# One side's H replicated by DMA instead of TensorE, H in fp32, and the spreads behind the first contraction of a layer

## What was changed

Side 1 of H for layers one and two of the loop (`h13_dram`) is stored to DRAM in fp32 and loaded replicated into `hrep`; TensorE spreads side 0 alone. H is made by fp32 matmuls, whose two row halves of TensorE take different rows of the batch, in two halves of a step's rows. The four spreads of a layer form one batch: that of the second layer stands behind the step's first contraction, that of the next step's first layer behind the fourth. GpSimd takes five of six units of side 1 whole, and the product `x2g`; VectorE takes all of side 0 and one unit of side 1, whose H ScalarE copies to PSUM. `x0rep` has two buffers. The diff, cut to its core:

```diff
...
-POOL_TILES = (3, 3, 4)
 BUFS = 3
-QUARTERS = 4
-QB = SIDE_B // QUARTERS
-GW = 3 * D + 2
+SLOTS = VGROUPS + 1
+HALVES = 2
+QB = SIDE_B // 2 // HALVES
+GW = 3 * D + 1
...
+POOL_UNITS = (0, 1, 2, 4, 5)
+SPREADS = 2 * SLOTS
+XREADS = 4
+COPIES = 3
...
+        spread_banks = [ps[:, b, :] for b in range(SLOTS)]
+        side1_bank = ps[:, 4, :]
+        acc = ps[:, 7, :]
+        H_BANKS, FIRST_BANKS = 5, 3
+        vt_banks = [ps[:, b, 0:CHUNK] for b in (4, 5, 6, 7, 5, 6)]
+        q_bank, y_bank = ps[:, 4, :], ps[:, 0, :]
...
+            def load_h(layer):
+                rows_ = h13_dram[layer * F:(layer + 1) * F, :]
+                src = rows_.rearrange("(v j) n -> v (j n)", v=V).unsqueeze(1).to_broadcast([V, U, VGROUPS * N])
+                sp.dma_start(hrep[0:K, layer * SLOTS:layer * SLOTS + VGROUPS, :].rearrange("p j n -> p (j n)"), src).then_inc(hrep_in[layer], 16)
+                src = rows_.unsqueeze(1).to_broadcast([F, EXTRA, N])
+                sp.dma_start(hrep[0:EXTRA * F, layer * SLOTS + VGROUPS, :], src).then_inc(hextra_in[layer], 16)
+            def store_h(m, buf):
+                sp.wait_ge(h_rest, halves_to(m, 1))
...
+                wait(sp, hrep_in[0], m * 16)
+                wait(sp, hextra_in[0], m * 16)
+                for layer in range(2):
+                    sp.dma_start(h13_dram[layer * F:(layer + 1) * F, :], hfull[REST:MH, buf, layer, :]).then_inc(h_stored, 16)
...
+                    sp.dma_start(h2_dram[:, side * N:(side + 1) * N], hfull[side * REST:side * REST + F, buf, 2, :]).then_inc(h_stored, 16)
+                sp.wait_ge(h_stored, (m + 1) * 64)
...
+                    sp.wait_ge(h_made, halves_to(n + 1, 0))
+                    load_x0t(n + 2, step.buf)
...
+                    load_x0(n + 1, 1 - step.buf)
+                    store_h(n + 1, 1 - step.buf)
+                    sp.wait_ge(pool_multiplied, pool_to(step, 2))
+                    sp.wait_ge(side1_copied, n * COPIES + 1)
+                    load_h(0)
+                    load_x0_extra(n + 1, 1 - step.buf)
+                    sp.wait_ge(multiplied, units_to(step, 5))
+                    sp.wait_ge(pool_multiplied, pool_to(step, 5))
+                    sp.wait_ge(extra_multiplied, n * XREADS + 4)
                     load_h2()
+                    load_h(1)
...
+            def make_h(c, bank, m, buf):
...
-                        last = nc.tensor.matmul(bank[0:MH, b * GW:(b + 1) * GW], x0split[:, buf, q * QB + b, 0:MH],
-                                                gwsplit[:, part, :], start=(part == 0), stop=(part == 1))
+                    for r in range(2):
+                        rows_ = slice(r * D, (r + 1) * D)
+                        last = nc.tensor.matmul(ps[0:MH, bank + r, b * GW:(b + 1) * GW], x0t_sb[rows_, buf, c * QB + b, :], gw_sb[rows_, :],
...
+            def next_h(c, m, buf):
+                pe.wait_ge(h_rest, m * HALVES + c)
+                make_h(c, H_BANKS, m, buf)
...
+            def spread_bank(buf, layer, b):
+                by = xsel[layer] if b == VGROUPS else vsel[layer][b]
+                nc.tensor.matmul(by_row(spread_banks[b][0:by.shape[1], :]), by[0:KH, :], hsplit[0:KH, buf, :, layer, :],
+                                 start=True, stop=True).then_inc(spread, 1)
...
+            def spread_b(step):
+                n = step.n
+                pe.wait_ge(multiplied, units_to(step, 2))
+                pe.wait_ge(extra_multiplied, n * XREADS + 1)
+                for b in range(SLOTS):
+                    spread_bank(step.buf, 1, b)
+            def spread_a_of_next(step):
+                n = step.n
+                pe.wait_ge(h_rest, halves_to(n + 1, 1))
+                pe.wait_ge(multiplied, units_to(step, 5))
+                pe.wait_ge(extra_multiplied, n * XREADS + 3)
+                for b in range(SLOTS):
+                    spread_bank(1 - step.buf, 0, b)
...
                 for i in range(TILES):
-                    if i == TILES - POOL_TILES[j]:
-                        pe.wait_ge(pool_multiplied, units_to(step, t))
                     for side in range(2):
                         last = nc.tensor.matmul(acc[side * O:(side + 1) * O, :], weights[0:k, j * TILES + i, :], prod[0:k, t % BUFS, side, i, :],
                                                 start=(j == 0 and i == 0), stop=False)
...
+                if step.has_next:
+                    next_h(1, n + 1, 1 - buf)
...
+                contract(step, 0)
...
+                contract(step, 1)
+                contract(step, 2)
+                if step.has_next2:
+                    next_h(0, n + 2, buf)
+                if step.first:
...
+                contract(step, 3)
+                if step.has_next:
+                    spread_a_of_next(step)
+                contract(step, 4)
+                contract(step, 5)
...
+            def heads(c, bank, m, buf):
+                act.wait_ge(h_made, halves_to(m, c))
+                made = h_in_banks(bank)
+                nc.scalar.copy(of_half(hsplit[0:F, buf, :, :, :].rearrange("h b l e -> h b (l e)"), c), made[0:F, :, :, 0:2 * D])
+                nc.scalar.activation(of_half(h3sum[0:MH, bass.ds(m * SIDE_B, SIDE_B)].unsqueeze(2), c)[:, :, :, 0],
+                                     made[0:MH, :, :, 3 * D], ACT.Identity, bias=gb3sum[0:MH, :]).then_inc(h_head, 1)
...
+            def copy_side1(slot, k):
+                nc.scalar.copy(side1_bank[0:k, :], hrep[0:k, slot, :]).then_inc(side1_copied, 1)
...
+            def copy_extra_a(n):
+                act.wait_ge(hextra_in[0], (n + 1) * 16)
+                wait(act, extra_multiplied, n * XREADS)
+                copy_side1(VGROUPS, KX[0])
...
+            def copy_first_b(step):
+                n = step.n
+                act.wait_ge(hrep_in[1], (n + 1) * 16)
+                act.wait_ge(extra_multiplied, n * XREADS + 2)
+                copy_side1(SLOTS, KB[0])
...
+            def rests(c, bank, m, buf):
+                dve.wait_ge(h_head, halves_to(m, c))
+                made = h_in_banks(bank)
+                split = hsplit[:, buf, :, :, :].rearrange("h b l e -> h b (l e)")
+                nc.vector.tensor_tensor(out=of_half(split[REST:MH, :, :], c), in0=made[0:F, :, :, 0:2 * D],
+                                        in1=of_half(split[0:F, :, :], c).bitcast(F32), op=ALU.subtract)
+                if c == 0:
+                    wait(dve, h_stored, (m - 1) * 64)
+                for r in range(2):
+                    out = hfull[:, buf, :, :].rearrange("h l (r c b e) -> h r c b l e", r=2, c=HALVES, e=D)[:, r, c, :, :, :]
+                    last = nc.vector.tensor_tensor(out=out, in0=made[0:MH, r, :, 0:3 * D].rearrange("h b (l e) -> h b l e", e=D),
+                                                   in1=gb_sb[0:MH, :].rearrange("h (l e) -> h l e", e=D).unsqueeze(1).to_broadcast([MH, QB, 3, D]),
+                                                   op=ALU.add)
+                last.then_inc(h_rest, 1)
...
-                last = nc.vector.tensor_tensor(out=prod[0:k, buf, 0, :, :], in0=ring[t][0][0:k, :].unsqueeze(1).to_broadcast([k, TILES, N]),
-                                               in1=x[:, :, 0:N], op=ALU.mult)
...
-                    last = nc.vector.tensor_tensor(out=prod[0:k, buf, 1, 0:own, :], in0=ring[t][1][0:k, :].unsqueeze(1).to_broadcast([k, own, N]),
-                                                   in1=x[:, 0:own, N:2 * N], op=ALU.mult)
-                last.then_inc(multiplied, 1)
+                x = x0rep[0:k, step.buf, 0:TILES, :] if layer == 0 else h2rep[0:k, 0:TILES, :]
+                if t not in POOL_UNITS:
+                    dve.wait_ge(side1_copied, n * COPIES + 2)
+                    nc.vector.tensor_tensor(out=prod[0:k, buf, 1, :, :], in0=side1_bank[0:k, :].unsqueeze(1).to_broadcast([k, TILES, N]),
+                                            in1=x[:, :, N:2 * N], op=ALU.mult).then_inc(side1_read, 1)
+                dve.wait_ge(spread, n * SPREADS + layer * SLOTS + j + 1)
+                nc.vector.tensor_tensor(out=prod[0:k, buf, 0, :, :], in0=spread_banks[j][0:k, :].unsqueeze(1).to_broadcast([k, TILES, N]),
+                                        in1=x[:, :, 0:N], op=ALU.mult).then_inc(multiplied, 1)
...
+            def run(step):
+                n, buf = step.n, step.buf
                 multiply(step, 0)
...
                 multiply(step, 1)
...
                 multiply(step, 2)
...
                 multiply_extra(step, 0)
...
+                if step.has_next:
+                    rests(1, H_BANKS, n + 1, 1 - buf)
                 multiply(step, 3)
                 multiply(step, 4)
...
+                if not step.first:
+                    sum_y(n - 1)
                 multiply(step, 5)
                 multiply_extra(step, 1)
...
+                if step.has_next2:
+                    rests(0, H_BANKS, n + 2, buf)
...
+            def multiply(step, t):
+                layer, j = unit(t)
```

(182 more changed lines are left out.)

346 lines of the change are left out of this document (94 added, 252 removed).

## The program it belongs to

```python
X = X0                                       # [512, 39, 64]
for gw, gb, cw, cb in layers:                # gw [64, 64], cw [64, 39, m]
    H = jnp.einsum('bhd,de->bhe', X0, gw) + gb
    Xn = jnp.einsum('bhd,bmd,ohm->bod', H, X, cw) + cb[None, :, None]
    pools.append(Xn.sum(axis=-1))
    X = Xn
return jnp.concatenate(pools, axis=-1) @ fcW.T + fcb
```

## Where the time went without the edit

| | |
|---|---|
| median time, three runs | 981.03 us |
| profiled execution, own time | 978.42 us |
| its span in the profile | 976.6 us |
| TensorE matmul busy | 944.7 us (97%) |
| VectorE busy | 792.4 us (81%) |
| GpSimd busy | 798.4 us (82%) |
| ScalarE busy | 287.0 us (29%) |
| DMA | 177.19 MB, mean 181 GB/s |
| share of TensorE in the chain that ended last | 93% |

### One profiled run, no edit

The page is one execution under the profiler, slowest core; times in us unless marked ns, Lnnn a source line. Parts: engine busy times, 40 slices in busy tenths (PEclk is TensorE's granted clock), DMA queues, the critical chain, the costliest instruction groups (busy, mean ns, idle before and its releaser), DMA issues.

```text
span 976.6 us, 13531 instructions
## 1 busy us (share of the span) xinstructions
PE 944.7 (97%) x4370; PEld 388.8 (40%) x4370; DVE 792.4 (81%) x913; ACT 287.0 (29%) x681; POOL 798.4 (82%) x237
## 2 busy tenths in 40 slices
PE   2979999999999999999999999999999999999997
PEld 1324444444444444444344444444444444444432
DVE  6368988888988888888888898888898888888884
ACT  3223322333332232232232332233333223223221
POOL 4558888889888889888888888888988888988884
PEclk9989999999999999999999999999999999999999
DMA  7534544544554544554554554454454454455340
GB/s 195 184 144 186 217 175 173 215 168 166 222 186 163 214 183 156 211 207 155 200 199 161 190 216 168 179 215 168 166 222 186 163 214 181 155 213 205 150 184 1
DMA packets 27313, 177.19 MB, mean 181 GB/s; under 512 B 4125, under 2 KB 4999, under 8 KB 19420
## 3 DMA queue, kind: packets, MB, share of 16 engines
q1 hardware_dynamic: 27300, 177.02, 48.8%
HBM read 171.49 MB, written 5.51 MB: 181 GB/s over the span
## 4 chain that ended last, share of the span: by engine, by line
PE 93%; DMA 2%; issue 1%; POOL 1%; POOLq 1%; SPq 1%; ACT 0%; DVE 0%
PE ps L349 68%; PE ps L331 10%; PE ps L355 6%; PE ps L318 5%; PE ps L336 4%; DMA cw_sb<-cw_dram 2%; POOL prod L713 1%; PE ps L366 1%; POOLq L76 1%; ACT hpool L471 0%; SPq L228 0%; SPq L277 0%; SPq L233 0%; DVE x2g L604 0%; DVE ysum L606 0%
## 5 line engine op out<-in xcount | busy, mean ns | idle before, releaser
L349 PE MATMUL ps<-prod,c 117*64 117x512 f32 (+1 forms) x3072 | 692.0, 599 | 7.1 <-POOL prod L713 7.1
L713 POOL TENSOR_TENSOR prod<-hpool,x0rep 117x1536 f32<-117x1536 f32 (+1 forms) x96 | 381.3, 3990 | 106.5 <-ACT hpool L471 99.7
L713 POOL TENSOR_TENSOR prod<-hpool,h2rep 126x1536 f32<-126x1536 f32 (+2 forms) x96 | 366.6, 3834 | 40.6 <-ACT hpool L471 40.6
L349 PEld LDWEIGHTS ps<-prod,c 117*64 117x64 f32 (+1 forms) x3072 | 216.1, 137 | 384.7 <-issue 363.6
L579 DVE TENSOR_TENSOR prod<-ps,x0rep 117x2048 f32<-117x2048 f32 x96 | 219.3, 2285 | 25.6 <-PE ps L331 24.8
L471 ACT COPY hpool<-ps 117x512 f32<-117x512 f32 x192 | 106.5, 588 | 453.0 <-PE ps L331 452.3
L579 DVE TENSOR_TENSOR prod<-ps,h2rep 117x2048 f32<-117x2048 f32 (+1 forms) x96 | 219.3, 2284 | 21.8 <-PE ps L331 21.8
L331 PE MATMUL ps<-hsplit,sel 104*117 104x512 f32 (+1 forms) x384 | 119.7, 421 | 5.8 <-DVE h2full L566 5.8
L560 DVE TENSOR_TENSOR hsplit<-ps,hsplit 39x256 fp32r<-39x256 f32 x256 | 108.2, 422 | 8.7 <-ACT h3sum L459 3.1
L597 DVE TENSOR_TENSOR prodx<-ps,h2rep 120x512 f32<-120x512 f32 x64 | 41.2, 686 | 80.2 <-PE ps L336 80.2
L456 ACT CAST hsplit<-ps 39x256 fp32r<-39x256 f32 x256 | 93.9, 367 | 8.2 <-POOL hsplit L696 3.7
(11 more groups left out here) (42 smaller groups left out, 221.4 us busy)
## 6 DMA issues: line engine op xcount, KB each, us to landing
h2rep<-h_scratch SPq DMA_DIRECT2D x32, 2016.0 KB
x0rep<-x0h_dram SPq DMA_DIRECT2D x32, 1872.0 KB
h2rep<-h_scratch SPq DMA_DIRECT2D x32, 480.0 KB
x0rep<-x0e_dram SPq DMA_DIRECT2D x32, 468.0 KB
x0t_sb<-x0t_dram SPq DMA_DIRECT2D x64, 156.0 KB, 9.0
h_scratch<-h2full SPq DMA_DIRECT2D x64, 78.0 KB
cw_sb<-cw_dram SPq DMA_DIRECT2D x1, 640.0 KB, 4.5
cw_sb<-cw_dram SPq DMA_DIRECT2D x1, 624.0 KB, 18.0
```

Of the source, the lines that this page charges most:

```text
L349: last = nc.tensor.matmul(acc[side * O:(side + 1) * O, :], weights[0:k, j * TILES + i, :], prod[0:k, t % BUFS, side, i, :], start=(j == 0 ...
L713: nc.gpsimd.tensor_tensor(out=prod[0:k, t % BUFS, 1, own, :], in0=hpool[0:k, t % VGROUPS, :].unsqueeze(1).to_broadcast([k, tiles, N]), in1 ...
```

## Timing with the edit

Run time went up by 3.6%.

The kernel with the change took 1014.78 us, median of four runs (1011.01 to 1019.23), beside 979.9 us for the kernel before in the same runs: a ratio of 1.0359, 95% interval 1.0311 to 1.0408. The forecast was 915 us. The profiled execution took 1011.01 us, its span is 1009.2 us.

What follows compares the result with a forecast made beforehand. TensorE was taken to bound the 29.05 us step; spreads save 2.2 us, 0.1 us is given back twice, leaving about 27.0. Over 32 steps that gains some 66 us: likeliest 915 us, range 890 to 950.

Steps and rivals of the forecast that it cites:

- TensorE's step falls to about 27.0 us: TensorE's steady step in the loop: from 29.05 us to about 27.0, a gain of 2.0 to 2.1 us.
- Halving the spreads: TensorE's blocks between contractions: sixteen spreads a step become eight, so eight times 0.28, or 2.2 us, leave TensorE.
- H at its old price: H on TensorE in fp32 by row halves: half the matmuls, several passes each, taken at today's 0.92 us per two quarters.
- the small wait for the eviction: Between a layer's last contraction and the next layer's first, H alone must cover the 0.69 us eviction: 0.1 us lost twice.
- GpSimd's load: GpSimd per step: five whole units of 4.57 to 5.04 us and product x1*t, about 24.5 us, some 2 us slack.
- VectorE's: VectorE's load per step: seven products of 2.28 us, four small ones and longer H work, about 23 us.
- The DMA engines, at about 0.7 of 27 us, fit: DMA engines get 1.9 MB more a step: busy 0.49 of 29.05 us becomes about 0.7 of 27.
- The strongest way to the other side: GpSimd's five units wait for side 1's H through DRAM; 3 us reach TensorE: 30 us steps, about 1012 us; slower 0.09.
- VectorE has read the old banks when the spreads are due: Spreads on TensorE are placed so that VectorE has read the old banks about when they are due; no size given.
- The start costs nothing: Before the first contraction: one more store and load, but the tables already hold TensorE there; no cost counted.

## Looking back

### Why the prediction was wrong, and where it was right

The main cause of the slowdown, as the runs showed it: in SyncE's queue the load of `x0rep`, the next step's replicated X0 (1.9 MB), stands in front of the store of H, and nothing behind it. Neither needs the other. The next loads of H (into `hrep`) must wait until that store has landed, and the next store until those loads have landed, so every step's transfers form one serial chain, 27 us of transfers and about 3 us of empty queue, which is longer than TensorE's 27.1 us. With `x0rep`'s load issued behind the store, before the wait for it, and nothing else altered, the kernel took 948.64 us instead of 1014.78, and was faster than the kernel before (980.59 us on that chip).

- *TensorE's step falls to about 27.0 us.* Right as far as TensorE's own work goes (27.05 us of the step of 30.4). Where the chain was broken (two slots in DRAM for H, and `x0rep`'s load behind the store), neighbouring steps took 27.2 us on average (504.81 to 613.51 us, four steps) and the kernel 929.99 us; with the loads of H cut to 64 elements a partition it took 920.67 us. Halving the spreads, H at its old price (0.90 us against 0.92) and the small wait for the eviction (0.20 us) all came as forecast, and so did GpSimd's load (23.8 us a step against 24.5) and VectorE's (22.1 against 23).
- *The DMA engines, at about 0.7 of 27 us, fit.* The step that failed. The share came out at 0.72 of 30.4 us, but a share says only how busy the engines are on average. Store and loads wait for each other's landings: in 20 steps SyncE waited 12.9 us a step for the loads of H before it could store, and 6.9 us for the store before it could load again. So transfers can't be moved into the idle part, and there was less of it than the share suggests: while the transfers ran back to back for 27 us the share read 0.81. The forecast read the DMA engines as a sum of bytes, not as a chain that has a length of its own.
- *The strongest way to the other side: H through DRAM is waited for in every step, 30 us a step, 1012 us.* That is what happened, 30.0 us and 1014.78 us; the forecast gave 0.09 to all slower outcomes. One part differs: the wait reached TensorE less through GpSimd's units than through VectorE, whose own product of side 1 and small products need ScalarE's copy of `hrep`; TensorE's waits are for VectorE's products, 1.93 us before a batch of spreads.
- *VectorE has read the old banks when the spreads are due.* Not in the kernel as it ran, where TensorE waited 1.93 us for it, but this isn't the cause: with both batches of spreads put one contraction later the kernel took 1021.8 us, and with the chain broken and the spreads left in place that wait was gone.
- *The start costs nothing.* Wrong: in the profiled execution the first contraction began at 42.62 us, 8.3 us later than the 34.33 of the kernel before. The size moves from run to run: in the six variants of the changed kernel it began at 37.87 to 40.25 us.

Three neighbours of the main cause were measured by themselves. Two slots in DRAM alone, which free the store from the earlier loads, gave 1023.5 us; the store put first and waited for at once, with `x0rep`'s load behind the wait, gave 1018.52 us. Neither pays, and in both the queue ran empty behind the store (DMA share 0.00 for a microsecond, 0.25 over the 5 us around the store). Once `x0rep` fills that gap, the two slots are worth another 18.7 us (948.64 to 929.99 us; 0.969 and 0.9467 of the kernel before on their chips); by the steps, 28.05 and 27.2 us, the one slot still cost TensorE some waits. Why two slots alone were some 9 us slower than the change itself was not followed up.

The Trainium skill, page "DMA: Bandwidth & Descriptors", section "Rules for kernel authors", says that a DMA that reads what an earlier one wrote has to be issued after a wait for the earlier one's semaphore. All the runs keep that wait; what it costs depended here on what lay in the queue: 6.9 us a step in the change, 0.3 us (6.3 us in 20 steps) with `x0rep`'s load behind the store.

The Trainium skill's page "Perfetto Trace Analysis", section "What 'DMA-bound' means", says that a DMA-bound kernel is bound on specific DMA engines, on an issuing sequencer whose track is solid with DMA slices, or on SBUF's reading. Here the measurement differs from the first two: the engines' share was 0.72 and SyncE spent most of a step waiting, and still the DMA chain set the step. No run here shows SBUF's reading.

### What to carry to other kernels

Price a round trip through DRAM as a chain, from the last read of the old data over store, landing and load to the first use, with everything that stands in front of it in its queue, and compare its length with the step; the DMA engines' busy share can't tell. Issue an independent load right behind a store that must be waited for, and before the wait: behind it the load covers the store's landing, in front it delays it. When breaking such a chain, half measures can give nothing: here the earlier store alone left the time where it was (1018.52 us), and the second slot alone did not shorten it (1023.5 us).

### What the runs showed of the hardware

- A store of 0.3 MB with `x0rep`'s 1.9 MB in front of it held the next load back until 7.5 us after the store's last issue; with nothing in front, until 2.3 us after it, both with an empty queue behind the store and with `x0rep`'s 1.9 MB there.
- VectorE's copy of the second selection table (128x480, fp32 to fp32r, SBUF to SBUF) took 4.55 us in the changed kernel, 1.38 to 2.94 us in its six variants, and 0.41 us in the kernel before, where no GpSimd product ran beside it. In each of the seven it started while one of three GpSimd products of some 4.5 us was running, and ended 0.27 to 0.31 us after the end of that product, however much of the product was left: in the changed kernel it started at 32.28 us, 0.2 us into a product that ended at 36.56 us, and ended at 36.83. So in these runs the copy was held until the GpSimd product had ended. The changed kernel met the longest wait of the seven, which is part of its late start.
- GpSimd's product of 117x2048 took 4.55 us in every group of the changed kernel, where one group of the kernel before took 5.04 us. There VectorE's product of two SBUF tiles was still running when GpSimd's began, and ended about 0.5 us into it (512.73 to 513.74 us, against a start at 513.20). That the one held up the other was not tested by itself.
- After TensorE's wait of 1.93 us that ended at 547.42 us, the granted clock was 0.50 between 548 and 550 us, TensorE's lower level of 1.2 GHz, and the next 32 contraction records took 8.00 us instead of 7.09. After the equal wait that ended at 517.04 us it stayed at 1.00, and the 32 records took 7.09 us.
